# State-space block and expert FFN on one core: body 0 reordered, and each FFN two states earlier with the routing weight inside VectorE's product

**Profile.** One profiled execution on the slowest core, in us unless ns is written; L12 is line 12 of the kernel. 1 busy time (PEld: TensorE's weight loads), 2 busy tenths in 40 slices (PEclk: granted clock), 3 DMA queues, 4 the chain that ended last, 5 costly groups with the idle time before them and its releaser, 6 DMA issues.

```text
span 210.9 us, 2737 instructions
## 1 busy us (share of the span) xinstructions
PE 170.0 (81%) x914; PEld 143.3 (68%) x914; DVE 154.5 (73%) x246; ACT 119.0 (56%) x240; POOL 145.4 (69%) x127
## 2 busy tenths in 40 slices
PE   8779985951538289996795999778869998989994
PEld 8648954841537278875694888567758877878883
DVE  0785987969692999299989955998999397457410
ACT  4376399997431573856736639476554873053330
POOL 0267919979999998979899699789997942100000
PEclk9996999597555558999998599999979999999999
DMA  5906995992710523040403800000010000010001
GB/s 166 295 30 250 411 424 210 359 418 56 300 64 0 200 51 148 17 185 0 200 0 120 326 5 0 2 0 3 0 50 0 2 0 3 0 50 3 0 0 50
DMA packets 6797, 23.18 MB, mean 110 GB/s; under 512 B 1144, under 2 KB 4096, under 8 KB 4736
## 3 DMA queue, kind: packets, MB, share of 16 engines
q1 hardware_dynamic: 5168, 21.69, 27.0%
q10 hardware_dynamic: 1616, 1.33, 2.0%
HBM read 21.84 MB, written 1.18 MB: 109 GB/s over the span
## 4 chain that ended last, share of the span: by engine, by line
POOL 37%; PE 23%; DVE 16%; issue 11%; ACT 10%; DMA 2%; POOLq 0%; SPq 0%; DVEq 0%
POOL dbu L341 17%; POOL ch L351 8%; POOL raw_gs L378 6%; PE wb L1000 5%; DVE conv_h L627 4%; PE wb L854 4%; DVE hps L627 3%; POOL wlo L356 2%; DMA conv_h<-in_conv_w_t 2%; ACT dab L455 2%; POOL du L363 2%; POOL x_sb L368 2%; PE yb L1000 2%; DVE fnm L688 1%; PE yb L893 1%
## 5 line engine op out<-in xcount | busy, mean ns | idle before, releaser
L341 POOL TENSOR_TENSOR dbu<-du,b_rows 128x512 f32<-128x512 f32 x62 | 78.2, 1279 | 6.9 <-DMA b_rows<-bc_hbm 6.6
L455 ACT ACTIVATE dab<-delta,a_neg 128x255 f32<-128x255 f32 x128 | 54.9, 467 | 42.9 <-DVE conv_h L627 26.2
L627 DVE TENSOR_TENSOR_SCAN hps<-dab,dbu 128x512 f32<-128x512 f32 x38 | 46.5, 1224 | 9.3 <-ACT dab L455 5.9
L893 PE MATMUL yb<-consts_sb,ch 128*128 128x128 f32 x256 | 43.5, 312 | 10.2 <-POOL ch L351 6.2
L893 PEld LDWEIGHTS yb<-consts_sb,ch 128*128 128x128 f32 x256 | 36.4, 163 | 17.1 <-POOL ch L351 7.7
L351 POOL TENSOR_TENSOR ch<-conv_h,c_rows 128x512 f32<-128x512 f32 x24 | 30.7, 1277 | 13.8 <-DVE conv_h L627 13.7
L627 DVE TENSOR_TENSOR_SCAN conv_h<-dab,dbu 128x512 f32<-128x512 f32 x26 | 31.6, 1216 | 1.0 <-POOL dbu L341 0.6
L648 DVE TENSOR_TENSOR ch<-hps,c_rows 128x512 f32<-128x512 f32 x38 | 26.3, 692 | 1.3
L1000 PE MATMUL wb<-down_sb,raw_gs 128*128 128x256 f32 x112 | 26.4, 380 | 0.6 <-DVE raw_gs L748 0.6
L945 PE MATMUL wb<-whi,ctx_hi 128*128 128x512 f32 x56 | 25.9, 463 | 0.0
L947 PE MATMUL wb<-whi,ctx_lo 128*128 128x512 f32 x56 | 23.7, 423 | 0.0
(11 more groups left out here) (142 smaller groups left out, 254.5 us busy)
## 6 DMA issues: line engine op xcount, KB each, us to landing
b_rows<-bc_hbm SPq DMA_DIRECT2D x7, 1024.0 KB, 5.1
c_rows<-bc_hbm SPq DMA_DIRECT2D x7, 1024.0 KB, 6.1
raw_gs<-in_w_gate_up SPq DMA_DIRECT2D x1, 2048.0 KB, 11.7
x_sb<-in_x ACTq DMA_DIRECT2D x1, 1024.0 KB, 8.4
down_sb<-in_w_down SPq DMA_DIRECT2D x1, 1024.0 KB, 16.9
out<-x_sb SPq DMA_DIRECT2D x3, 256.0 KB, 2.2
conv_h<-in_conv_w_t SPq DMA_DIRECT2D x1, 512.0 KB, 4.7
b_rows<-bc_hbm SPq DMA_DIRECT2D x1, 512.0 KB, 6.4
```

The lines of the kernel that those rows point to most:

```text
L341: gp.tensor_tensor(halves(dbu[:, g % RING, :]), du[:, b % 2, :, :], row_of(b_rows, b, n), ALU.mult)\
L455: last = act.activation(dst[:, c, 1:L], delta[:, b, c, 1:L], ACT.Exp, scale=a_neg[:, c, n:n + 1])
L627: dve.tensor_tensor_scan(dst, dab[g % DA][:, :], dbu[:, g % RING, :], 0.0, ALU.mult, ALU.add)\
L893: return pe.matmul(yb[:, o:o + P], src[:, c, t * P:(t + 1) * P], ident, start=False, stop=stop, is_transpose=True)
```

**Old kernel.**

- median of three runs: 213.72 us
- profiled execution: time, span: 212.74 us, 210.9 us
- DVE busy: 154.5 us (73%)
- POOL busy: 145.4 us (69%)
- PE busy: 170.0 us (81%)
- ACT busy: 119.0 us (56%)
- chain that ended last: POOL 37%, PE 23%, DVE 16%, issue 11%, ACT 10%
- first scan of bodies 0, 1, 2, 3: 17.21, 55.96, 99.80, 140.11 us
- last scan: 176.05 us

**Task.**

```python
x = x + tanh(g_xattn[0]) * ssm(ctx_1024, layernorm(x))      # x: (4, 256, 256), ctx: (4, 256, 128)
x = x + tanh(g_ffn[0]) * ffn(layernorm(x))

def ssm(hidden, z):                                         # 256 channels, 16 states
    u = silu(conv4(in_proj_w @ hidden) + conv_b)
    dt_lo, Bm, Cm = x_proj_w @ u
    delta = softplus(dt_proj_w @ dt_lo + dt_proj_b)
    A = -exp(A_log)
    # for each of 256 steps and each of 16 states:
    state = state * exp(delta * A) + (delta * u) * Bm
    y = sum_over_states(state * Cm) + D * u
    return y * silu(z)

def ffn(x):                                                 # 8 experts, hidden 128, top 2
    w = top2(softmax(x @ router_w)), normalised to sum 1
    return sum_e w[e] * ((silu(x @ gate[e]) * (x @ up[e])) @ down[e])
```

**Modification.** In body 0 the second half of the B and C rows is loaded before the FFN weights, all C products are DVE's, the C rows of states 0 and 1 are spread before the projection of batch 1, and the Silu of z, the weight copies (`HIGH_AT`) and the low parts come later, in another placing. In bodies 1 to 3 the stages of the FFN stand two states earlier in every engine's list. DVE gates y in place in PSUM at state 0, adds the residual itself and takes over 7 C products a body, where it had 9, 9 and 8; POOL computes the shift of the normalisation. POOL's product of gate and routing weight is gone: DVE multiplies gate, weight and up in one operation for each expert, four of 128x128 in place of one of 128x512. The transposed z and the third quarter of the down products no longer stand after body 3, and 16 warming products stand there in place of 8. Two small results of the router go to PSUM.

```diff
-    FCHAIN = 11
-    FVAR = 5
+    FCHAIN = 13
+    FVAR = 6
 
 
     ON_DVE = [
-        [0, 1, 2, 3, 4, 6, 7, 8, 9, 10, 12, 13, 14, 15],
-        [1, 3, 5, 7, 9, 11, 13, 14, 15],
-        [1, 3, 5, 7, 9, 11, 13, 14, 15],
-        [1, 3, 5, 7, 9, 11, 13, 15],
+        list(range(NS)),
+        [1, 3, 5, 8, 10, 13, 15],
+        [1, 3, 5, 8, 10, 13, 15],
+        [1, 3, 5, 8, 10, 13, 15],
     ]
+
+
+    HIGH_AT = {7: (0,), 8: (1, 2), 9: (3, 4), 10: (5,), 13: (6,), 14: (7,)}
...
+            spread(1)
             sp_.dma_start(router_sb[:, :, :], w_router).then_inc(ld_ffn, 16)
             sp_.dma_start(raw_gs[:, :], w_gate_up.rearrange("p c w e f -> p (c w e f)")).then_inc(ld_ffn, 16)
-            spread(1)
...
+            def low_router():
+                gp.wait_ge(whi_ready, 1)
+                gp.tensor_tensor(rlo, router_sb[:, :, :], rhi.bitcast(fp32), ALU.subtract).then_inc(wlo_ready, 1)
...
-            def add_residual(b):
-                gp.wait_ge(yg_ready, b + 1)
-                gp.tensor_tensor(flat(x_sb[:, b, :, :]), flat(yg), flat(x_sb[:, b, :, :]), ALU.add).then_inc(x1_ready, 1)
-
             def inv_std(b):
                 gp.wait_ge(fchain, FCHAIN * b + FVAR)
                 gp.tensor_tensor(frs[:, :], fve[:, :], minus_half.to_broadcast([P, TC]), ALU.pow).then_inc(frs_ready, 1)
-
-            def weigh(b, q):
-                if q == 0:
-                    gp.wait_ge(w_ready, b + 1)
-                gp.wait_ge(w_read[bank_of(f"g{q}", b)], nth(f"g{q}", b) + 1)
-                gp.tensor_tensor(by_expert(gs, q), by_expert(gs, q), weights_of(q), ALU.mult).then_inc(gw_ready, 1)
+                gp.wait_ge(frs_ready, b + 1)
+                gp.tensor_tensor(fnm[:, :], fneg[:, :], frs[:, :], ALU.mult).then_inc(fnm_ready, 1)
...
+                    if ffn and n == 1:
+                        inv_std(b - 1)
                     if not on_dve(b, n):
                         c_times_h(b, n)
-                    if ffn and n == 2:
-                        add_residual(b - 1)
-                    if ffn and n == 3:
-                        inv_std(b - 1)
-                    if not ffn and 5 <= n < 5 + PIECES:
-                        low_weights(n - 5)
-                    if ffn and 9 <= n < 9 + NQ:
-                        weigh(b - 1, n - 9)
+                    if not ffn and n == 7:
+                        low_router()
+                    if not ffn and 8 <= n < 8 + PIECES:
+                        low_weights(n - 8)
...
-                        z_silu(0)
                         act.preload_act_table_set(EXP_SET)
                     if not ffn and n == 4:
                         for k in range(1, B):
@@ -527,26 +519,30 @@
                         for k in range(1, B):
                             softplus(k)
                         act.preload_act_table_set(EXP_SET)
-                    if not ffn and 3 <= n < 3 + PIECES:
-                        high_weights(n - 3)
-                    if not ffn and n == 9:
+                    if not ffn and n == 11:
+                        act.preload_act_table_set(SILU_SET)
+                        z_silu(0)
+                        act.preload_act_table_set(EXP_SET)
+                    if not ffn and n in HIGH_AT:
+                        for k in HIGH_AT[n]:
+                            high_weights(k)
+                    if not ffn and n == 15:
                         z_turned(0)
-                    if b >= 2 and n == 0:
-                        hidden_out(b - 2, 3)
-                        z_turned(b - 1)
-                    if ffn and n == 4:
+                    if ffn and n == 2:
                         normalise(b - 1)
+                    if ffn and n == 3:
+                        xn_high(b - 1)
                     if ffn and n == 5:
-                        xn_high(b - 1)
-                    if ffn and n == 7:
                         router_exp(b - 1)
                         act.preload_act_table_set(SILU_SET)
                         for q in range(NQ):
                             gate_silu(b - 1, q)
                         z_silu(b)
                         act.preload_act_table_set(EXP_SET)
-                    if ffn and n >= 13:
-                        hidden_out(b - 1, n - 13)
+                    if ffn and 11 <= n < 11 + NQ:
+                        hidden_out(b - 1, n - 11)
+                    if ffn and n == 15:
+                        z_turned(b)
...
-            hidden_out(last_b - 1, 3)
-            z_turned(last_b)
...
-                else:
-                    dve.wait_ge(x1_ready, b)
-                dve.scalar_tensor_tensor(flat(yg), yb[:, :], tg[:, 0:1], flat(szt), ALU.mult, ALU.mult)\
+                dve.scalar_tensor_tensor(yb[:, :], yb[:, :], tg[:, 0:1], flat(szt), ALU.mult, ALU.mult)\
                    .then_inc(yg_ready, 1)
+                dve.wait_ge(yg_ready, b + 1)
+                dve.tensor_tensor(flat(x_sb[:, b, :, :]), yb[:, :], flat(x_sb[:, b, :, :]), ALU.add).then_inc(x1_ready, 1)
...
+                dve.tensor_scalar(fneg[:, :], fmv[:, :, 0], -1.0, None, ALU.mult).then_inc(fchain, 1)
...
+            def weighed(src, q):
+
+                t, half = q // HALVES, q % HALVES
+                for e in range(QE):
+                    cols_e = slice(e * F, (e + 1) * F)
+                    ex = half * QE + e
+                    last = dve.scalar_tensor_tensor(gs[:, q, cols_e], gs[:, q, cols_e], wt[:, t, ex:ex + 1],
+                                                    src[:, cols_e], ALU.mult, ALU.mult)
+                return last
 
             def hidden(b, q):
-                k = bank_of(f"u{q}", b)
-                dve.wait_ge(gw_ready, NQ * b + q + 1)
+                k, kg = bank_of(f"u{q}", b), bank_of(f"g{q}", b)
+                dve.wait_ge(w_read[kg], nth(f"g{q}", b) + 1)
                 dve.wait_ge(w_full[k], nth(f"u{q}", b) + 1)
-                dve.tensor_tensor(gs[:, q, :], wb[k][:, :], gs[:, q, :], ALU.mult).then_inc(w_read[k], 1)
-
-            def weigh_direct(b, q):
+                weighed(wb[k], q).then_inc(w_read[k], 1)
+
+            def hidden_direct(q):
                 dve.wait_ge(gs_ready, q + 1)
-                dve.tensor_tensor(by_expert(gs, q), by_expert(gs, q), weights_of(q), ALU.mult).then_inc(gw_ready, 1)
-
-            def hidden_direct(b, q):
-                dve.wait_ge(gw_ready, NQ * b + q + 1)
                 dve.wait_ge(tail_full, tail_count(f"u{q}"))
-                dve.tensor_tensor(gs[:, q, :], tail_ups[q][:, :], gs[:, q, :], ALU.mult).then_inc(hid_ready, 1)
+                weighed(tail_ups[q], q).then_inc(hid_ready, 1)
...
-                    if not ffn and n == 9:
-                        low_router()
-                    if ffn and n == 2:
+                    if ffn and n == 0:
                         gate_y(b - 1)
-                    if ffn and n == 3:
                         row_stats(b - 1)
-                    if b >= 2 and n == 5:
+                    if b >= 2 and n == 3:
                         finish(b - 2)
                     if ffn and n == 4:
-                        row_shift(b - 1)
-                    if ffn and n == 6:
                         xn_low(b - 1)
-                    if ffn and n == 7:
+                    if ffn and n == 5:
                         k = bank_of("sc", b - 1)
                         dve.wait_ge(w_full[k], nth("sc", b - 1) + 1)
                         router_max(b - 1, wb[k])
-                        router_ranks(b - 1, wb[k], w_read[k])
-                    if ffn and n == 8:
+                        router_ranks(b - 1, wb[k])
+                    if ffn and n == 6:
                         k = bank_of("sc", b - 1)
-                        router_weights(b - 1, w_read[k], nth("sc", b - 1) + 1)
-                    if ffn and n >= 10 and n - 10 < NQ:
-                        hidden(b - 1, n - 10)
+                        router_weights(b - 1, wb[k], w_read[k])
+                    if ffn and n >= 8 and n - 8 < NQ:
+                        hidden(b - 1, n - 8)
...
-                    elif b > 0:
-                        turn_state(b - 1, n - TLAG + NS)
-                    if b >= 2 and n in (2, 3):
-                        downs_of(b - 2, n)
+                    elif b > 0 and n == 0:
+                        for k in range(NS - TLAG, NS):
+                            turn_state(b - 1, k)
+                    if b >= 2 and n == 1:
+                        downs_of(b - 2, 3)
                     if not ffn and n == 2:
                         in_proj_of(3)
                         for k in range(1, B):
@@ -1039,36 +1030,38 @@
                     if not ffn and n == 4:
                         for k in range(1, B):
                             dt_proj(k)
-                    if not ffn and n == 8:
+                    if not ffn and n == 14:
                         turn_z(0)
-                    if ffn and n == 5:
+                    if ffn and n == 3:
                         turn_xn(b - 1)
```

(95 more changed lines are left out.)

**After the run.** Slower: a run takes 4.2% more time than it did.

After the change the kernel takes 222.24 us in the median of four runs (220.84 to 222.72), before it 213.55 us in the same comparison: a ratio of 1.0418 (95% interval 1.0378 to 1.0458), 8.7 us more. The profiled execution took 222.56 us, with a span of 220.8 us.

The account below looks back on a forecast made before the run. DVE and POOL were taken to share the bound: POOL nearly full in body 0, DVE's order in bodies 1 to 3, held by PE and ACT at the FFN. 213.7 - 1.2 (body 2) - 1.5 (tail), predicted 211.0 us, range 207.0 to 215.0.

Parts of the forecast that it names:

- the slow side: Whole kernel: POOL 3 us behind through body 1, longer hidden products on DVE's chain, about 216.5 us; slower by over 1%: 0.18.
- The FFN starts about 3.7 us earlier after a body's first scan: Bodies 2 and 3: two states (3.1 us) fewer ahead of the hidden product; 1.2 us off body 2, nothing off body 3.
- Body 0: DVE 3 us sooner at state 10, and nothing up to body 2, since POOL is late.: Body 0: DVE gains some 3 us by state 10; POOL entering body 1 some 3 us late returns most of it.
- the zero: Start to body 2: no net gain or loss counted.
- Four products of 128x128 cost 0.2 us more than one of 128x512.: DVE's hidden product, bodies 2 and 3: four at an estimated 0.21 us replace one of 0.69 us, 0.2 us more each time.
- The waits for PE stay, those for ACT shrink.: FFN in bodies 2 and 3: the wait on PE (3.50 us) stays, the wait on ACT (1.21 us) shrinks a little.
- Tail 1.5 us shorter, since PE's leftover FFN work is done earlier.: Tail: about 2 us of the gate's 3.02 us wait go, less 0.5 us for doubled warming and POOL's shift.

**Why the prediction was wrong.**

The forecast was 211 us, with 216.5 us as the slow side; the kernel took 222.24 us, and 4.2% more where 1.2% less was forecast.

**Main cause.** The gate of y was moved from state 2 to state 0 of each body, to a place where the transposes that it needs are not done. DVE runs its list in order, so it stands there and no scan runs: 9.28, 4.05 and 2.76 us in bodies 1 to 3 and 5.18 us in the tail, 21.3 us in all, against 3.02 before. With the gate at state 0 as the only edit of the kernel before, the time was 219.5 us beside 213.4, which is 3.0% where the whole change cost 4.2%. From the other side, the kernel after with only three placements altered (PE's wait for the weights and its down products behind the transposes, the weight copies earlier) had gates that waited 4.7 us in all for PE, and was 1.7% slower than before in place of 4.2%. The Trainium skill, page "PSUM — Partial Sum Buffer", section "Engine vs sequencer instructions", says that the queues of the three other compute engines are strict FIFO and that matmuls start and complete in program order. The trace agrees at both ends of the wait: PE's transposes at 104.12 us stand behind two groups of down products of 1.89 us, and behind DVE's gate at 105.63 us no scan starts before 108.37 us.

**The rest.** PE waited for the last low part of the weights ahead of the last two transposes of body 0, and that part now came at 60.93 us, 3.9 us later. With that wait moved behind the transposes the kernel after took 2.8% more than before in place of 4.2%. These 1.4% and the gate's 3.0% come near the whole loss, but costs don't simply add here: with the FFN and its gate put two states back and all else kept, 3.3% remained, though the gates waited only 8.3 us. So the early gate is enough for most of the loss, and taking it away is not enough to win it back.

**Step by step.**

- *"The FFN starts about 3.7 us earlier after a body's first scan"*: this is the step that failed. The prediction gave the gates inside the bodies no wait at all. The positions in the lists were two states earlier, the work was not. The low part of the normalised rows came 14.8 us behind the first scan of body 2 (115.20 - 100.37), and 14.4 us before the change (114.18 - 99.80); in body 3 it was 13.5 us in place of 14.4. The two states of scans that used to run ahead of the gate now ran behind its wait, and 3.1 us were lost in body 2 where 1.2 us were to be won, and 3.9 us in body 3 where nothing was to change.
- *Body 0: DVE 3 us sooner at state 10, and nothing up to body 2, since POOL is late.* The scan of state 10 came at 39.57 us in place of 44.14, 4.6 us sooner, and body 2 began at 100.37 in place of 99.80, so the zero was nearly right, by luck: 3.5 us were won up to body 1 and 4.1 us lost in it. With body 0 alone rearranged the time was unchanged (ratio 0.9993). The reason given was half right. POOL's last low part did end 3.9 us later, but POOL entered body 1 only 0.2 us later than before (its first C product at 62.12 in place of 61.93), not 3 us. Its delay reached DVE by a way that the prediction had not looked for: PE's wait for the last low part, and the gate's 9.28 us behind it. With PE's wait moved behind the transposes, body 1 took 44.4 us in place of 47.9.
- *Four products of 128x128 cost 0.2 us more than one of 128x512.* Mis-sized: 1.11 us in place of 0.68, 0.43 us more. The estimate had taken 0.21 us apiece, the distance of two overlapping operations of 0.30 us, and the new operation takes 0.34 us and starts every 0.26 us ((1.11 - 0.34) / 3). The direction was right, and with the weight given back to POOL the kernel after still took 221.98 us. The Trainium skill, page "VectorE: DVE Perf Modes", section "The TRN2 errata — SBUF-src ops pay a fixed extra latency per instruction", gives (N+151)/0.96 ns for a float32 addition of two tensors. An estimate worked out from that page is 0.69 us at 512 columns and 0.29 us at 128, and the trace agrees with 0.69 and 0.30 us for products of two tensors. A quarter of the columns thus takes well over a quarter of the time.
- *The waits for PE stay, those for ACT shrink.* Nearly right: in body 2 they were 4.03 us in place of 3.50 and 0.76 in place of 1.21, but over the three bodies DVE waited 11.3 us for PE ahead of the hidden products in place of 8.9.
- *Tail 1.5 us shorter, since PE's leftover FFN work is done earlier.* It was not done earlier: two groups of down products still stood ahead of the last transposes, the gate waited 5.18 us in place of 3.02, and the tail grew by 2.3 us.

**What stays open.** Why 3.3% remained with the FFN and its gate two states back. The trace suggests the block of gate, residual and statistics in a row on DVE, and no run separates it. The four-piece product is the other candidate: as the only edit of the kernel before it took 214.68 to 219.05 us beside 213.17. No run had both the FFN two states back and the weight back on POOL.

**What to carry to other kernels.**

Before a step is moved forward in one engine's list, write down when its last input is ready, and what stands ahead of that input in the producer's list: here a consumer moved ahead of its producer only stood and waited, with the useful work behind it. A wait that no one stood behind (PE for the last weight part, 2.20 us ahead of body 1, while DVE had two scans to run and its gate then waited for nothing) became DVE's longest in the bodies, 9.28 us, when the gate moved up to it and the last part came later. It pays to keep independent work between a step that waits and the steps behind it, as the kernel before did with its scans.

**What the runs showed of the hardware.**

TensorE's granted clock was lower in the profile of the kernel after: 0.88 from 100 to 144 us and from 144 to 186 us, about bodies 2 and 3, where the kernel before had 0.91 (100 to 140 us) and 0.96 (140 to 178 us). Behind PE's waits of 0.94 and 1.49 us, late in body 1, the granted clock was 0.50 from 96 to 98 us, the lower of its two levels, 1.2 and 2.4 GHz. A group of eight down products there took 3.24 us, against 1.89 us for such a group 4 us later (at 100.23 us):

```profile
95.84 3.24 PE L990 MATMUL wb<-down_sb,raw_gs 128*128 128x256 f32 x8
```

So a wait that the other engines cause may cost a second time on PE, but that the waits lowered the clock is not shown: in the kernel before, such a group behind a wait of 1.29 us (96.21 us) took 1.89 us at a granted clock of 1.00. The share of this in the loss was not separated.
